# Latent attention: bf16 pieces and transposing DMAs around the softmax, head weights split six units ahead

### Which function is being tuned?

```python
def _L1_xattn_ref(hidden_q, kv_c, Wq, w_kc_q, w_kc_kv, W_qr, W_kr, Wo):
    ...
    DIM_Q, H, K, D_C, D_CQ, R = (512, 16, 128, 128, 384, 64)
    ...
    q_hk = (hidden_q @ Wq.T).reshape(Bv, Sv, H, K)
    q_big = jnp.einsum('bshk,hkq->bshq', q_hk, w_kc_q)
    ...
    q_big = _apply_rope(q_big, sin_q[None, :, None, :], cos_q[None, :, None, :])
    ...
    kv_r = _apply_rope(kv_c, sin_k[None], cos_k[None])
    q_r = jnp.einsum('bshq,hqr->bhsr', q_big, W_qr)
    k_r = jnp.einsum('bld,hdr->bhlr', kv_r, W_kr)
    scores = jnp.einsum('bhsr,bhlr->bhsl', q_r, k_r)
    attn = jax.nn.softmax(scores, axis=-1)
    ctx_c = jnp.einsum('bhsl,bld->bhsd', attn, kv_r)
    ctx_lat = jnp.einsum('bhsd,hkd->bhsk', ctx_c, w_kc_kv)
    ctx = ctx_lat.transpose(0, 2, 1, 3).reshape(Bv, Sv, H * K)
    return ctx @ Wo.T
```

### What was edited?

The scores, the transposes of the exponentials and the product with kv leave fp32. kv and its transpose are split into bf16 pieces in the preparation (`kvh`, `kvl`, `kh`, `kl`); `qr` is split by ScalarE and VectorE (`qrh`, `qrl`); scores and context take three bf16 passes each. The maximum is no longer subtracted by VectorE from all scores: it is negated and given to ScalarE's four exponentials as a bias. ScalarE and GpSimd split the exponentials into `ph` and `pl`, and two transposing DMAs per unit, issued by SyncE, put them into `pTh` and `pTl` in place of TensorE's transposes and ScalarE's copy. The context and the output products run one unit later (lags 4 and 5 or 6 in place of 3 and 4 or 5). Each head's weight pieces are split six units ahead of their use in place of four, and SyncE's loads of weights stand among its transposes.

```diff
--- before.py
+++ after.py
@@ -2230,8 +2230,10 @@
     stay = Places(c, 56 * KB)
     ch, cl = stay([P, NH2, D], BF16), stay([P, NH2, D], BF16)
     qkh, qkl = stay([P, NH2, W_QK], BF16), stay([P, NH2, W_QK], BF16)
-    kvr, kvT = stay([P, NT, DC2]), stay([P, NT * P])
+    kvh, kvl = stay([P, NT, DC2], BF16), stay([P, NT, DC2], BF16)
+    kh, kl = stay([P, NT * P], BF16), stay([P, NT * P], BF16)
     tab, wf = stay([P, 2, NQC, P]), stay([P, W_HEAD])
+    ph, pl = stay([P, 2, 512], BF16), stay([P, 2, 512], BF16)
     w_in, t_in = sem("w_loaded"), sem("tab_loaded")
 
...
+        kvr = kv
...
@@ -2260,9 +2264,12 @@
             step = Steps(g, steps)
             step(g.tensor_tensor(t[:, :, 0:half], kv[:, :, half:], repeated(ktab[:, 1, 0:half], NT), ALU.mult))
             step(g.tensor_tensor(t[:, :, half:], kv[:, :, 0:half], repeated(ktab[:, 1, half:], NT), ALU.mult))
+            step.wait()
             step(g.tensor_tensor(kvr, kv, repeated(ktab[:, 0, :], NT), ALU.mult))
             step.wait()
             g.tensor_tensor(flat(kvr), flat(kvr), flat(t), ALU.add).then_inc(kv_ready, 1)
+            g.wait_ge(kvh_ready, 1)
+            g.tensor_tensor(flat(kvl), flat(kvr), flat(kvh), ALU.subtract).then_inc(kvl_ready, 1)
 
         @block.scalar
         def _(act):
@@ -2271,9 +2278,12 @@
                 act.activation(qkh[:, h, :], bank(c, 6 + h % 2)[:, 0:W_QK], ACT.Copy).then_inc(qkh_ready, 1)
                 act.wait_ge(c_ps, h + 1)
                 act.activation(ch[:, h, :], bank(c, 4 + h % 2), ACT.Copy).then_inc(ch_ready, 1)
+                if h == NH2 // 2:
+                    act.wait_ge(kv_ready, 1)
+                    act.activation(flat(kvh), flat(kvr), ACT.Copy).then_inc(kvh_ready, 1)
             for g in range(NB):
                 act.wait_ge(kT_ps, g + 1)
-                act.activation(kvT[:, g * 512:(g + 1) * 512], bank(c, g), ACT.Copy).then_inc(kvT_ready, 1)
+                act.activation(kh[:, g * 512:(g + 1) * 512], bank(c, g), ACT.Copy).then_inc(kh_ready, 1)
 
         @block.vector
         def _(dve):
@@ -2282,6 +2292,10 @@
                 dve.tensor_tensor(qkl[:, h, :], bank(c, 6 + h % 2)[:, 0:W_QK], qkh[:, h, :], ALU.subtract).then_inc(qkl_ready, 1)
                 dve.wait_ge(ch_ready, h + 1)
                 dve.tensor_tensor(cl[:, h, :], bank(c, 4 + h % 2), ch[:, h, :], ALU.subtract).then_inc(cl_ready, 1)
+            for g in range(NB):
+                dve.wait_ge(kh_ready, g + 1)
+                own = slice(g * 512, (g + 1) * 512)
+                dve.tensor_tensor(kl[:, own], bank(c, g), kh[:, own], ALU.subtract).then_inc(kl_ready, 1)
 
         @block.tensor
         def _(pe):
@@ -2317,17 +2331,19 @@
         hkh, hkl = sb("hkh", [P, 2, 512], BF16), sb("hkl", [P, 2, 512], BF16)
         A, B = sb("A", [P, NQC, 512]), sb("B", [P, NQC, 512])
         yh, yl = sb("yh", [P, 2 * NQC, 512], BF16), sb("yl", [P, 2 * NQC, 512], BF16)
-        qr = sb("qr", [P, 512])
+        qrh, qrl = sb("qrh", [P, 512], BF16), sb("qrl", [P, 512], BF16)
         ex = sb("exp", [P, 2, 512])
-        mx, sm, rsum = sb("max", [P, 2, 4]), sb("sum", [P, 2, 4]), sb("rsum", [P, 4, 4])
-        pT, kvg = sb("pT", [P, 512]), sb("kvg", [P, 4, DC2])
+        mx, nmx, sm = (sb(n, [P, 2, 4]) for n in ("max", "neg_max", "sum"))
+        rsum = sb("rsum", [P, 4, 4])
+        pTh, pTl = sb("pTh", [P, 2, 4, P], BF16), sb("pTl", [P, 2, 4, P], BF16)
...
         xh, xl = sb("ctxh", [P, 2, 512], BF16), sb("ctxl", [P, 2, 512], BF16)
         wh_ready, wl_ready = sem("wh_ready"), sem("wl_ready")
...
+        AHEAD = 2
+        WEND = U - NB - AHEAD
+
+        def ahead(i):
+            return (i + AHEAD) // NB + 1, (i + AHEAD) % NB
 
         with nc.Block() as block:
             @block.sync
             def _(sp):
-                def load_next(h, s):
-                    wait(sp, wl_ready, (h + 1) * NB)
+                def load_next(h):
+                    sp.wait_ge(wl_ready, (h + 1) * NB)
                     load_head(sp, h + 1)
 
-                staggered(sp, NH2 - 1, [(0, load_next)])
+                load_next(0)
+                load_next(1)
+                for i in range(U):
+                    sp.wait_ge(pl_ready, i + 1)
+                    wait(sp, ctx_ps, i - 1)
+                    for src, dst in ((ph, pTh), (pl, pTl)):
+                        sp.dma_start_transpose(dst[:, i % 2], src[:, i % 2, :]).then_inc(turned[i % 2], 16)
+                    if i % NB == 2 and i // NB + 3 < NH2:
+                        load_next(i // NB + 2)
+                for x in turned:
+                    sp.wait_ge(x, U // 2 * 32)
 
             @block.scalar
             def _(act):
@@ -2359,27 +2388,22 @@
                     act.wait_ge(w_in, (h + 1) * 16)
                     act.activation(at(pieces(head(wh, h * NB)), j), at(pieces(wf[:]), j), ACT.Copy).then_inc(wh_ready, 1)
 
-                for j in range(NB):
-                    w_high(0, j)
+                for n in range(NB + AHEAD):
+                    w_high(n // NB, n % NB)
 
                 def next_weights(i, s):
-                    wait(act, qr_ps, i - NB)
-                    w_high(i // NB + 1, i % NB)
+                    wait(act, qr_ps, i - AHEAD)
+                    w_high(*ahead(i))
 
                 def hk_high(i, s):
                     act.wait_ge(hk_ps, i + 1)
                     wait(act, big_ps, (i - 1) * NQP)
                     act.activation(hkh[:, s, :], b_hk, ACT.Copy).then_inc(hkh_ready, 1)
 
-                def kv_copy(i, s):
-                    wait(act, ctx_ps, i)
-                    src = kvr[:, (i % NB) * 4:(i % NB) * 4 + 4, :] if isinstance(i, int) else kvr[:, bass.ds((i % NB) * 4, 4), :]
-                    act.activation(kvg[:], src, ACT.Copy).then_inc(kvg_ready, 1)
-
-                def pT_copy(i, s):
-                    act.wait_ge(pT_ps, i + 1)
-                    wait(act, ctx_ps, i)
-                    act.activation(pT[:], b_pc, ACT.Copy).then_inc(pT_ready, 1)
+                def p_high(i, s):
+                    act.wait_ge(exp_ready, (i + 1) * 4)
+                    wait(act, turned[s], i // 2 * 32)
+                    act.activation(ph[:, s, :], ex[:, s, :], ACT.Copy).then_inc(ph_ready, 1)
 
                 def ctx_high(i, s):
                     act.wait_ge(ctx_ps, i + 1)
@@ -2389,7 +2413,7 @@
                 def qr_copy(i, s):
                     act.wait_ge(qr_ps, i + 1)
                     wait(act, s_ps, i)
-                    act.activation(qr[:], b_qr, ACT.Copy).then_inc(qr_ready, 1)
+                    act.activation(qrh[:], b_qr, ACT.Copy).then_inc(qr_ready, 1)
 
                 def y_high(n):
                     def f(i, s):
@@ -2399,12 +2423,15 @@
                     return f
 
                 def exp(i, s):
-                    act.wait_ge(sub_ready, i + 1)
-                    act.activation(ex[:, s, :], ex[:, s, :], ACT.Exp).then_inc(exp_ready, 1)
-
-                staggered(act, U, [(3, exp), (0, hk_high), (0, next_weights, wanted), (1, y_high(0)), (3, pT_copy),
-                                   (2, qr_copy), (1, y_high(1)), (2, kv_copy), (3, ctx_high),
-                                   (1, y_high(2))], peel=4, cuts=[U - NB])
+                    act.wait_ge(nmx_ready, i + 1)
+                    wait(act, pl_ready, i - 1)
+                    for j in range(4):
+                        jj = slice(j * P, (j + 1) * P)
+                        act.activation(ex[:, s, jj], b_s[:, jj], ACT.Exp, bias=nmx[:, s, j:j + 1]).then_inc(exp_ready, 1)
+
+                staggered(act, U, [(3, exp), (0, hk_high), (1, y_high(0)), (3, p_high),
+                                   (2, qr_copy), (1, y_high(1)), (4, ctx_high),
+                                   (1, y_high(2)), (0, next_weights, lambda i: i < WEND)], peel=4, cuts=[WEND])
 
             @block.gpsimd
             def _(g):
@@ -2413,11 +2440,11 @@
                     g.tensor_tensor(at(pieces(head(wl, h * NB)), j), at(pieces(wf[:]), j), at(pieces(head(wh, h * NB)), j),
                                     ALU.subtract).then_inc(wl_ready, 1)
 
-                for j in range(NB):
-                    w_low(0, j)
+                for n in range(NB + AHEAD):
+                    w_low(n // NB, n % NB)
 
                 def next_weights(i, s):
-                    w_low(i // NB + 1, i % NB)
+                    w_low(*ahead(i))
 
                 def add(n):
                     def f(i, s):
@@ -2431,8 +2458,12 @@
                         g.tensor_tensor(yl[:, s * NQC + n, :], A[:, n, :], yh[:, s * NQC + n, :], ALU.subtract).then_inc(yl_ready, 1)
                     return f
 
-                staggered(g, U, [(1, add(1)), (1, low(0)), (1, low(1)), (1, add(2)), (1, low(2)), (0, next_weights, wanted),
-                                 (0, add(0))], peel=4, cuts=[U - NB])
+                def p_low(i, s):
+                    g.wait_ge(ph_ready, i + 1)
```

(70 more changed lines are left out.)

### Where does the old version spend its time?

How to read it: one execution, slowest core, us unless ns; L and a number is a source line. 1 busy time by engine, 2 the same in 40 slices (tenths; PEclk the granted TensorE clock), 3 DMA queues, 4 the chain that set the end, 5 groups by cost and what they waited for, 6 DMA issues and landing times. The chain is left out here.

```text
span 3775.5 us, 62296 instructions
## 1 busy us (share of the span) xinstructions
PE 3207.5 (85%) x17434; PEld 1997.2 (53%) x17434; DVE 2807.9 (74%) x4744; ACT 1576.7 (42%) x2750; POOL 1781.6 (47%) x1188
## 2 busy tenths in 40 slices
PE   2479975699899727669999999978999999979999
PEld 1268852588567514336566665644555555544444
DVE  5779966799777566278879797875887788885555
ACT  3667736677444212124343343434444444432111
POOL 1289941899501026253525253324666666650221
PEclk9689987799899658879999999989999999988999
DMA  3100011000100245220100101011000000000001
GB/s 126 45 1 1 0 45 45 1 1 0 53 23 17 106 145 139 64 82 1 39 0 0 39 0 68 14 31 44 12 11 11 11 11 11 6 20 25 25 25 44
DMA packets 74094, 126.67 MB, mean 34 GB/s; under 512 B 26878, under 2 KB 36590, under 8 KB 71186
## 3 DMA queue, kind: packets, MB, share of 16 engines
q1 hardware_dynamic: 68466, 116.92, 9.1%
q0 software_dynamic: 3920, 8.44, 1.2%
q10 hardware_dynamic: 1616, 0.16, 0.0%
HBM read 100.67 MB, written 20.64 MB: 32 GB/s over the span
## 5 line engine op out<-in xcount | busy, mean ns | idle before, releaser
L739 DVE TENSOR_TENSOR_SCAN X<-wq_in,pair 128x1024 f32<-128x1024 f32 x256 | 562.4, 2265 | 49.5 <-ACT wq_in L704 24.5
L781 POOL TENSOR_TENSOR X<-X,cbc 128x1024 f32<-128x1024 f32 x256 | 539.8, 2136 | 22.7 <-DVE X L739 19.9
L833 PE MATMUL pair<-X,ident_f 128*128 128x256 f32 x2048 | 486.8, 381 | 14.4 <-POOL X L781 14.4
L833 PEld LDWEIGHTS pair<-X,ident_f 128*128 128x128 f32 x2048 | 371.9, 191 | 64.2 <-POOL X L781 19.9
L704 ACT ACTIVATE wq_in<-dt,A 128x508 f32 (+1 forms) x512 | 325.3, 707 | 131.6 <-DVE X L739 131.4
L1092 PE MATMUL pair<-arena 128*128 128x512 bf16 (+1 forms) x960 | 365.0, 380 | 6.5 <-DVE arena L2004 2.3
L1093 PE MATMUL pair<-arena 128*128 128x512 bf16 (+1 forms) x960 | 365.1, 380 | 0.0
L1094 PE MATMUL pair<-arena 128*128 128x512 bf16 (+1 forms) x960 | 364.9, 380 | 0.0
L1922 POOL TENSOR_TENSOR arena<-arena,minus_half 128x5 f32<-128x5 f32 x64 | 103.3, 1614 | 482.5 <-DVE arena L2043 482.5
L2425 POOL TENSOR_TENSOR arena<-arena 128x512 f32<-128x512 f32 x192 | 241.5, 1272 | 152.8 <-DVE arena L2451 152.8
L1092 PE MATMUL pair<-arena,zh 128*128 (+2 forms) x768 | 268.5, 350 | 25.7 <-POOL arena L1796 23.4
(11 more groups left out here) (396 smaller groups left out, 7460.5 us busy)
## 6 DMA issues: line engine op xcount, KB each, us to landing
arena<-in_w_qkv SPq DMA_DIRECT2D x4, 2560.0 KB, 9.0
ff_wf<-in_ff_w SPq DMA_DIRECT2D x11, 768.0 KB, 4.3
cbc<-c_rows SPq DMA_DIRECT2D x8, 1024.0 KB, 8.0
ex_wf<-in_ex_w SPq DMA_DIRECT2D x8, 1024.0 KB, 5.9
arena<-in_w_latent SPq DMA_DIRECT2D x16, 512.0 KB, 3.6
ex_kept<-kept_counts SPq DMA_DIRECT2D x7, 1024.0 KB, 9.3
expert_sums<-moe_zeros SPq DMA_DIRECT2D x1, 4864.0 KB, 15.7
w_in_f<-in_w_in SPq DMA_DIRECT2D x1, 4096.0 KB, 14.2
```

The source lines that it names most:

```text
L739: dve.tensor_tensor_scan(hst[:, k % RING, :], a, PR[k % 2][:], 0.0, ALU.mult, ALU.add).then_inc(h_ready, 1)
L781: g.tensor_tensor(hst[:, k % RING, :], hst[:, k % RING, :], cbc[:, nq, b0 * SN * P:(b0 + 2) * SN * P], ALU.mult).then_inc(hc_ready, 1)
L833: ins = pe.matmul(out, c.ident_f[:], src[:, :, n, :], start=False, stop=(nq == NST // SN - 1 and p == 1 and n == SN - 1))
```

### How long did it take before?

| | before |
|---|---|
| time, median of 3 (range), us | 3777.97 (3774.64 to 3778.33) |
| time of the profiled execution, us | 3777.46 |
| its span, us | 3775.5 |
| TensorE busy in the span, us (share) | 3207.5 (85%) |
| VectorE busy | 2807.9 (74%) |
| GpSimd busy | 1781.6 (47%) |
| ScalarE busy | 1576.7 (42%) |
| mean granted TensorE clock, share of full | 0.921 |

### What happened to the run time?

Run time went down by 1.7%.

The kernel after takes 3713.58 us (median; 3712.4 to 3716.92), the kernel before, run beside it, 3776.3 us (3773.96 to 3778.33): a ratio of 0.9833 (95% interval 0.9822 to 0.9845), 62.7 us or 1.7% faster.

A forecast was written before the change was run, and what follows sets the result against it. The prediction took TensorE to set the loop's pace, with VectorE having little left. From 3778 us it took off 47 us (0.75 us saved a unit) and added about 10 us paid once: 3741 us, range 3722 to 3765.

The forecast's parts named there:

- The products: Latent attention loop, TensorE: 2.22 us of fp32 work replaced by 24 bf16 products taking 1.34 us, net gain 0.88 us a unit.
- VectorE giving back 0.1 to 0.2 us a unit: Loop, VectorE: about 0.2 us more work and waiting for qr's high part take back 0.1 to 0.2 us a unit.
- The weight lead: Loop, TensorE: 0.13 us a unit of waiting, late weights included, stood in the starting value; no gain booked for it.
- What is paid once: Outside the loop's steady units: about 10 us for two more weight pieces ahead, a longer tail and splitting kv.
- The hidden transposes: Loop, transposing DMAs: under 5 us for the pair against about 6 us before the context product, so hidden.
- The strongest way to the other side: Loop: transposes landing after 6 us close a chain; at 8 us a pair, 12.6 us a unit, 3825 us; slower overall 0.09.

### Why was the prediction right in its direction and wrong in its size?

The main cause of the 62.7 us: TensorE sets the pace of the latent attention's loop, and its list got 0.88 us shorter in each of 64 units, from 11.93 to 11.05 us. With the weight lead of six units alone, the kernel before took 3766.6 us, so about 53 us are the changed products and 10 to 11 us the lead. In the traces, from the first to the last maximum over the scores, the loop took 756.6 us before, 742.4 us with the lead alone and 688.9 us after the change: 14.2 us for the lead and 53.5 us for the products, less 5.1 us paid once.

- **The products, right.** The prediction took out 2.22 us of fp32 work (transposes, context, scores) and put in 24 bf16 products at 0.056 us, 1.34 us. The trace after shows 1.34 us for them and 0.88 us won, to the hundredth. The Trainium skill, "TensorE: Matmul & The Clock Gate", section "Wait — 56ns, not 53.3ns?", states 55.6 and 215.7 ns from start to start for 128 and 512 columns at 2.4 GHz; the trace agrees, with 0.056 and 0.215 us, each product with a weight load of its own. 45 products of 512 columns and 24 of 128 make up the measured unit of 11.05 us, so the products alone fill it.
- **VectorE giving back 0.1 to 0.2 us a unit, wrong, 8 us.** The prediction added VectorE's work up to about 10.3 of 11.1 us and let its waits for ScalarE spill over. VectorE was busy 89% and waited 0.78 us a unit for the high part of qr, but TensorE did not wait for it: it was busy 200.00 of 200 us, with its products at their closest distance through the unit. With one more VectorE instruction of 0.99 us a unit, at 96% busy, the kernel took 3716.5 us and a unit still 11.05 us. With the scores back in fp32, which relieves VectorE by 0.69 us, it became slower, 3733.1 us. Here an engine's small reserve was no cost since its results came ahead of their use.
- **The weight lead, not counted, 14 us, the largest miss.** The prediction had TensorE's 0.13 us a unit of waiting, "the late weights included", in its starting value and then booked nothing for their going. By the starts it was 0.73 us in every fourth unit, and at the first change of head one wait of 2.70 us for GpSimd's weight piece with a lowered clock behind it (0.84), 4.6 us together. With the lead of six units alone all of it was gone. The busy share understated it, since a product is recorded 0.38 us long where the next may start after 0.215 us. The unit of 12.0 us was a mean over three at 11.93 and one at 12.66 us, and over the shorter ones at the loop's ends.
- **What is paid once, too high, 5 us.** About 10 us was taken; 1.5 us ahead of the loop and 3.6 us behind it were measured. The products won 53.5 us in the loop where 0.88 x 63 is 55.4, as the units at its end do not win 0.88 us. 8 + 14 + 5 - 2 = 25 of the 27 us between prediction and result; the kernel before, whose median was 1.7 us lower beside the kernel after, is the rest.
- **The hidden transposes, right, with less room than it seems.** The prediction allowed under 5 us for the pair against 6 us. The second of the pair is issued 1.25 us after the first and lands 2.5 us after its issue, so 3.75 us of the 5.8 us from issue to the context product. With each issued twice, 2.5 us more, the kernel took 3778.0 us: all gain was lost. The strongest way to the other side that the prediction named, transposes landing too late, is real, two DMAs away, though the cost came by another way than the chain it described: in every second unit TensorE waited only 0.29 us, and then its 24 short products took 2.41 in place of 1.34 us; in the others the scores took 1.05 in place of 0.67 us. That the loss came out at the size of the gain is chance.
- **The two parts of the change are not independent.** With the lead put back to four units, the splitting at its old places in ScalarE's and GpSimd's lists, and the loads ahead of the transposes in SyncE's queue, the kernel took 3732.2 us: 19 us lost, where the lead was worth 10.7 us before the change. With the loads behind the transposes it took 3791.0 us, slower than the kernel before: ScalarE waited up to 4.4 us for a load, and in seven heads TensorE's clock fell behind the wait that followed, about 11 us in all.

Open: why the fp32 scores cost 0.95 us after bf16 products and 0.89 us after fp32 ones, and what slows the short products after a wait.

### What carries over to other kernels?

Where one engine is busy nearly all the time, sum its list by distances of starts, and look at single periods instead of their mean: a wait in every fourth unit hides in a mean, and the busy share makes it smaller than it is. Do not charge a second engine's high share to the time unless a result of it is seen to come late. When a DMA takes over a step, it also takes a place in its queue and a slack: ask what stands behind it there, and leave room. What a wait of TensorE costs depends on what stands behind it: 0.29 us ahead of 24 short products cost 1.36 us, and 1.12 us ahead of products of 512 columns cost no more than itself.

### What was not expected of the hardware?

- Short products in a stream can take nearly twice as long behind a wait. 128-column bf16 products came 0.056 us apart in the kernel after; with each transpose issued twice, behind a wait of 0.29 us, 24 of them came on average 0.100 us apart (3010.13 to 3012.54 us). In the units between, where the context product did not wait, the context again took 0.67 us, but the scores behind it 1.05 us (3022.93 to 3023.98), so a wait directly ahead is not all of it. With the weights four units ahead and the loads behind the transposes, the twelve of the scores took 1.22 us behind a wait of 2.61 us (3026.18 to 3027.40). The granted clock was 0.99 to 1.00 in all of these stretches. The trace puts the weight loads' waits there down to issue; the cause behind that was not tested.
- Four transposes of 128x512 bf16 in a row from one queue issue in 5.12 us, 1.28 us each, and each still lands 2.5 us after its issue (median; 4.4 at most). Up to four in a row, the issue, and not the transfer, sets how fast one queue turns tiles of this size.
- The clock can fall behind a short wait, and need not. In the run with the loads behind the transposes, TensorE waited 2.61 us at one change of head (up to 3026.18 us), did twelve short products at a clock of 0.99, and was then granted 0.50 from 3027.40 to 3030.70 us, its 1.2 GHz level: eight products of 512 columns started 0.42 to 0.43 us apart. Behind a wait of 2.57 us at the next change of head (up to 3076.49 us) the granted clock stayed at 1.00. What decides it was not tested.
